# One core, four graph layers: one gathered neighbour fewer, one selected by products more, and a reordered seam between batches

## The chip, the cores and the metric

The kernel runs on one core of one Trainium2 chip. The metric is the device time of one execution in microseconds (us). A core has five engines that run their own instruction queues in order: PE (TensorE, matrix products into PSUM), DVE (VectorE), ACT (ScalarE), POOL (GpSimd) and SP (SyncE, which only issues DMAs here). They meet through semaphores.

## What is computed

Inputs are x (8 batches of 1024 nodes with 128 features, f32) and adj (8 x 1024 x 1024, int32, about 1.6% ones, symmetric, with ones on the diagonal). Four residual layers follow one another:

```python
h = jnp.maximum(_layernorm(x, axis=-1), 0.0)
x = x + _L0_gnn_ref(adj, h, L0_gnn_W, L0_gnn_b)   # layer 0
h = jnp.maximum(_layernorm(x, axis=-1), 0.0)
x = x + _L1_gnn_ref(h, adj, L1_gnn_W, L1_gnn_a)   # layer 1, one head, ELU
h = jnp.maximum(_layernorm(x, axis=-1), 0.0)
x = x + _L2_gnn_ref(h, adj, L2_gnn_W, L2_gnn_b, L2_gnn_a)   # layer 2, four heads
h = jnp.maximum(_layernorm(x, axis=-1), 0.0)
x = x + _L3_gnn_ref(h, adj, L3_gnn_W, L3_gnn_a)   # layer 3, one head
```

Layer 0 takes, for each node, the elementwise maximum over the features of its first 25 neighbours (by index), joins it to the node's own features and applies one weight matrix, bias and ReLU. Layers 1 to 3 are graph attention: scores from two vectors a, leaky ReLU, softmax over the neighbours, a weighted sum of the features; layer 1 applies ELU to the result.

## The kernel before

**Tiling.** A batch is 8 tiles of 128 nodes, in two halves of four tiles. The loop over batches is `turn`; each engine has its own. Beside layers 1 to 3 of batch b, the kernel prepares layer 0 of batch b+1, in steps that tables place by (layer, step): TURNS (transposing the mask), RANKS (rank of each neighbour by products on PE), CODES, LISTS (`list_sets`, the row indices for the gathers), MAXIMA (`take_maximum`), ONE_HOTS (`pick`) and UNIT_MAXIMA (`fold`). A layer's attention has 8 steps (layer 2: 16), one per tile of output; step i = -1 is what stands ahead of them.

**Layer 0's maximum** has two sources. The first FIRST = 23 neighbours (15 in batch 0) come by gathers: POOL issues one indirect DMA for each neighbour number and tile (`gather`, L467), 184 a batch, into three slots; `take_maximum` (L587, L591) reduces a slot on DVE and frees it. A table holds, for every group of four nodes, the maximum over each subset, so that one gathered row can stand for several neighbours. The last NP = 25 - FIRST = 2 of each half come by a *unit*: DVE makes a one-hot matrix from the ranks (`pick`, L623), PE multiplies it with the features split into three bf16 parts (`unit`, L1295, 24 products of 512 columns), and `fold` (L633, L636) takes the maximum into aggT. `join` (L645) puts the two sources together. With NP = 2, units 0 and 1 belong to half 0, units 2 and 3 to half 1: unit 0 runs at the start of layer 2, unit 1 after layer 2's score vectors are spread, units 2 and 3 at the same places of layer 3. Half 0 has two buffers for one-hots and half 1 too.

**The seam.** In `turn`, half 0 of layer 0's result is added (L875), its statistics taken (L488) and normed (`invert`, L494 to L510); then tile 7 is reduced, joined, multiplied (`sage_agg`, L1327), and half 1 is added, normed, and transposed (L1308). PE's rank products of tile pair 2 (L1268) stand between the halves; they write ps_acc and wait for half 0's L875. The bias and own-feature products of layer 0 (`sage_bias` L1333, `sage_h` L1327) are all done at step 7 of layer 3. DVE's last work of a turn is `list_sets` of tile 1 of the batch after next.

**A layer's start.** ACT writes the normed h (L1031), PE transposes it, ACT copies it to hT (`keep_turned`, L1082), PE makes eight feature products (L1416) and ACT copies each (L1113), all after both halves. Then the scores, three exponentials, and the split of the weighted features into three bf16 parts (L1127, L1134, L774). In layer 1 the three steps that split x into rows for the units stand between these: `part_high` (ACT, L1074), `part_remainder` (DVE, L650), `part_middle` (ACT, L1078), `part_last` (DVE, L657). SP's load of x waits for the last.

**ELU** (L822 to L861). For each pair of tiles DVE forms y, then min(y, 0), ACT its exponential, and DVE adds max(y, 0) and later exp - 1.

## Time and profile before

| | us |
|---|---|
| median of 3 runs | 2219.88 (2218.84 to 2220.26) |
| the profiled execution | 2216.77 |
| its span, first to last instruction | 2214.7 |

| engine | busy us | share of the span |
|---|---|---|
| PE | 1562.4 | 71% |
| DVE | 1606.8 | 73% |
| ACT | 1055.7 | 48% |
| POOL | 1537.7 | 69% |

No engine is busy all the time, and the mean granted clock of PE was 0.82 of full speed. POOL's figure leaves out the 0.30 us between two gathers. A row of a timeline gives the start, the time it covers, the engine, the line, the tiles, and in brackets the idle time before it and what ended that.

### The profile page before, as it was taken

How to read it: one execution, taken by the hardware profiler on the slowest of the kernel's cores; microseconds unless marked ns; L12 is line 12 of the kernel's file. 1: busy time of each engine (PE TensorE's matmuls, PEld its weight loads, DVE VectorE, ACT ScalarE, POOL GpSimd, SP SyncE). 2: the span in 40 equal slices, each digit the busy share in tenths (PEclk: the TensorE clock that was granted, in tenths of full speed). 3: DMA queues.
4: the chain of work that ended last, by engine and by line, in shares of the span. 5: the costliest groups of instructions: out<-in, count | busy, mean ns of one | idle time of the engine just before them, and what ended most of it. 6: DMA issues, size and time to landing. Idle time of an engine off the chain costs nothing.

```text
span 2214.7 us, 49247 instructions
## 1 busy us (share of the span) xinstructions
PE 1562.4 (71%) x20011; PEld 1218.8 (55%) x20053; DVE 1606.8 (73%) x4037; ACT 1055.7 (48%) x2129; POOL 1537.7 (69%) x1422
## 2 busy tenths in 40 slices
PE   3978568767687587776678586875687767773576
PEld 2434447555466366565476364664475654662475
DVE  4887787667877777857976778667777678765564
ACT  3232556434744446435554437434554356433553
POOL 4787777777877778777787777777777777771000
PEclk7989789777898698787897788976887788885897
DMA  6355422333223322343313432233223432220000
GB/s 206 107 195 186 96 69 41 78 89 88 52 58 89 87 70 54 68 93 83 68 45 79 92 84 52 60 90 95 60 54 77 90 77 48 56 58 12 1 3 10
DMA packets 94965, 167.15 MB, mean 75 GB/s; under 512 B 26514, under 2 KB 59924, under 8 KB 92692
## 3 DMA queue, kind: packets, MB, share of 16 engines
q0 software_dynamic: 45056, 92.36, 20.1%
q1 hardware_dynamic: 49684, 71.65, 10.0%
q8 instruction: 158, 2.59, 0.5%
q14 instruction: 67, 0.55, 0.1%
HBM read 142.94 MB, written 20.97 MB: 74 GB/s over the span
## 4 chain that ended last, share of the span: by engine, by line
PE 31%; DVE 28%; POOL 18%; issue 11%; ACT 9%; DMA 2%; SPq 1%; DVEq 0%; POOLq 0%; ACTq 0%
POOL gathered L467 18%; PE ps_acc L1470 8%; ACT edges L1092 4%; PE ps_acc L1295 3%; PE ps_s L1268 3%; PE ps_acc L1416 3%; DVE edges L698 3%; DVE edges L701 3%; PE ps_acc L1478 3%; PE ps_x L1380 2%; DVE edges L710 2%; DVE part L774 2%; DVE gathered L587 1%; PE ps_s L1295 1%; DVE edges L712 1%
## 5 line engine op out<-in xcount | busy, mean ns | idle before, releaser
L467 POOL DMA_INDIRECT gathered<-h_table,index x1408 | 1535.2, 1090 | 464.6 <-issue 426.4
L1470 PE MATMUL ps_acc<-part,edges 128*128 128x129 bf16 x6144 | 448.2, 237 | 190.9 <-DVE edges L701 190.9
L1470 PEld LDWEIGHTS ps_acc<-part,edges 128*128 128x128 bf16 x6144 | 407.8, 106 | 223.7 <-issue 151.7
L1478 PE MATMUL ps_acc<-part,edges 128*128 128x66 bf16 x6144 | 310.0, 198 | 122.5 <-DVE edges L710 115.7
L1154 ACT ACTIVATE cols<-ps_acc,t_neg 128x33 f32<-128x33 f32 (+1 forms) x384 | 127.3, 338 | 554.2 <-PE ps_acc L1470 380.5
L1478 PEld LDWEIGHTS ps_acc<-part,edges 128*128 128x128 bf16 x6144 | 273.3, 101 | 140.4 <-issue 123.5
L1483 PE MATMUL ps_acc<-npart,mask 128*128 128x66 bf16 x3072 | 274.1, 201 | 0.4 <-issue 0.4
L1092 ACT ACTIVATE edges<-ps_x,s_steep 128x1024 bf16<-128x1024 f32 x224 | 236.0, 1119 | 58.1 <-PE ps_x L1380 44.3
L1031 ACT ACTIVATE h<-xc,shift,rstd 128x128 f32<-128x128 f32 x192 | 79.0, 483 | 214.5 <-DVE shift L510 214.5
L587 DVE TENSOR_TENSOR gathered<-gathered 128x1408 f32<-128x1408 f32 (+3 forms) x128 | 158.3, 1237 | 29.1 <-DMA gathered<-h_table,index 26.9
L1483 PEld LDWEIGHTS ps_acc<-npart,mask 128*128 128x128 bf16 x3072 | 170.9, 101 | 0.5 <-issue 0.5
L710 DVE TENSOR_TENSOR edges<-edges,mask 128x1024 bf16<-128x1024 bf16 x224 | 143.8, 688 | 32.4 <-ACT edges L1092 31.1
L815 DVE TENSOR_TENSOR cols<-cols 128x258 f32<-128x258 f32 (+1 forms) x128 | 45.9, 359 | 141.6 <-ACT cols L1154 125.7
L1308 PE MATMUL ps_x<-ident,h 128*128 128x128 f32 x256 | 65.4, 326 | 105.7 <-ACT h L1031 103.1
L1092 ACT ACTIVATE edges<-ps_s,s_steep 128x1024 bf16<-128x1024 f32 x128 | 137.8, 1208 | 0.0
L1154 ACT ACTIVATE cols<-ps_acc,t_pos 128x33 f32<-128x33 f32 (+1 forms) x384 | 126.9, 337 | 0.0
L1295 PE MATMUL ps_s<-edges,h_part 128*128 128x512 bf16 x483 | 124.1, 420 | 3.1 <-issue 2.7
L1268 PE MATMUL ps_s<-near,minus_one 128*128 128x256 bf16 x700 | 110.1, 291 | 1.8 <-ACT ranks L1065 1.8
L1308 PEld LDWEIGHTS ps_x<-ident,h 128*128 128x128 f32 x256 | 34.9, 147 | 134.5 <-issue 110.0
L1048 ACT ACTIVATE near<-ps_mask 128x1024 bf16<-128x1024 bf16 x64 | 66.0, 1031 | 86.9 <-PE ps_mask L1256 83.6
L1416 PE MATMUL ps_acc<-wr,hT 128*128 128x131 f32 (+1 forms) x384 | 98.2, 401 | 10.7 <-ACT wh L1113 9.2
L1268 PE MATMUL ps_s<-near,before 128*128 128x256 bf16 x200 | 59.6, 302 | 50.8 <-issue 44.0
(162 smaller groups left out, 2704.0 us busy)
## 6 DMA issues: line engine op xcount, KB each, us to landing
adj_in<-in_adj_dram SPq DMA_DIRECT2D x64, 512.0 KB
gathered<-h_table,index POOLq DMA_INDIRECT x1408
h_table<-edges SPq DMA_DIRECT2D x16, 1024.0 KB, 6.4
edges<-in_x_dram SPq DMA_DIRECT2D x8, 512.0 KB, 5.3
x_next<-h_table SPq DMA_DIRECT2D x32, 128.0 KB
h<-h_table SPq DMA_DIRECT2D x32, 128.0 KB, 3.2
x_next<-in_x_dram SPq DMA_DIRECT2D x8, 512.0 KB
out_dram<-xc SPq DMA_DIRECT2D x16, 256.0 KB, 2.9
```

Of the source, the lines that this page charges most:

```text
L467: nc.gpsimd.indirect_dma_start(out=gathered[:, t % SLOTS, k * C:(k + 1) * C], out_offset=None, in_=rows, in_offset=bass.IndirectOffsetOnAx ...
L587: step(nc.vector.tensor_tensor(rows[:, 0:pairs, :], rows[:, 0:pairs, :], rows[:, left - pairs:left, :], ALU.max))
L710: ins = nc.vector.tensor_tensor(edges[:, g, t, :], edges[:, g, t, :], mask[:, t, :], ALU.min)
L1092: nc.scalar.activation(edges[:, g, t, :], s1_row(k).rearrange("p a n -> p (a n)"), ACT.Relu, bias=s2_steep[:, at:at + 1], scale=STEEP).the ...
L1154: ins = nc.scalar.activation(halves[:, i % 4, s, g * D1:(g + 1) * D1], acc[:, g, s, :], ACT.Copy, scale=e[:, at:at + 1])
L1268: ins = nc.tensor.matmul(dst[:, r % 2, j % 2 * 2 * P:(j % 2 + 1) * 2 * P].rearrange("p (t n) -> p t n", t=2), minus_one[:, 0:1].to_broadca ...
L1295: ins = nc.tensor.matmul(unit_bank(b, u), h0_part[:, k, j, :], one_hot(b, half, u)[:, j, :], start=(j == k == 0), stop=(j == T - 1 and k = ...
L1308: ins = nc.tensor.transpose(ps_x[:, half, t % 4 * P:(t % 4 + 1) * P], src[:, t, :], ident[:, :])
L1416: nc.tensor.matmul(o, hT[:, t * P:(t + 1) * P], wr[layer][:, :], start=True, stop=True)\
L1470: ins = nc.tensor.matmul(acc[:, side * D1:(side + 1) * D1], edges[:, 2 * side, j, t * P:(t + 1) * P], part[:, k, at:at + D1], start=(j == ...
L1478: nc.tensor.matmul(acc[:, g * 2 * D1:(g + 1) * 2 * D1], edges[:, g0 + g, j, t * P:(t + 1) * P], part[:, k, at:at + 2 * D1], start=(j == g ...
L1483: ins = nc.tensor.matmul(acc_v[:, :, 1, :], mask[:, j, t * P:(t + 1) * P], npart[:, k, at:at + HG * D1].rearrange("p (h d) -> p h d", h=HG ...
```

## The change

FIRST goes from 23 to 22 and so NP from 2 to 3: 22 rows are gathered and three neighbours of each half selected (units 0 to 2 and 3 to 5). Unit 2 follows unit 1 in layer 2, unit 5 follows unit 4 in layer 3 after fold 3. Besides:

- the seam: `sage_bias` and `sage_h` are split by halves, half 1's now behind half 0's features in the next turn; the ranks wait for ACT's last use of ps_acc instead of L875, and ACT keeps two of the four ahead of the norm; `list_sets` of tile 1 moves behind half 0's norm;
- the features: each half's four products and copies directly follow that half's transposes, and in layers 2 and 3 the first unit; on ACT, half 0's copies stand ahead of the norm of half 1;
- the split rows: the four steps move into steps 0, 2, 3 and 4 of layer 1, and SP's load of x behind two more adj loads;
- the norm: the shift of the inverse root's seed is folded into the multiplication by -0.5;
- the ELU: exp is taken of y itself and min(exp(y), 1) is added; the missing -1 is made up in layer 0's bias and its ReLU (max with -1).

```diff
-FIRST = 23
+FIRST = 22
...
+    PART_HIGH, PART_REST, PART_MIDDLE, PART_LAST = (1, 0), (1, 2), (1, 3), (1, 4)
...
-    ONE_HOTS = {(1, 5): 0, (2, -1): 1, (2, 10): 2, (2, 12): 3}
-    UNIT_MAXIMA = {(2, -1): 0, (3, 0): 3}
+    ONE_HOTS = {(1, 5): (0,), (2, -1): (1, 2), (2, 10): (3,), (2, 12): (4,), (3, -1): (5,)}
+    UNIT_MAXIMA = {(2, -1): 0, (3, 0): 4, (3, 1): 5}
...
-        unit_out = [ps_s[:, 0, :], ps_acc[:, 1, :], ps_s[:, 0, :], ps_s[:, 1, :]]
+        unit_out = [ps_s[:, 0, :], ps_acc[:, 0, :], ps_acc[:, 1, :], ps_s[:, 0, :], ps_s[:, 1, :], ps_s[:, 0, :]]
...
-                        if t == EARLY + 3:
+                        if t == EARLY + 5:
                             load_x(b + 1)
...
-                step(nc.vector.tensor_scalar(q.bitcast(I32), v.bitcast(I32), 1, None, ALU.logical_shift_right))
-                step.settle()
-                step(nc.vector.tensor_scalar(r.bitcast(I32), q.bitcast(I32), -1.0, float(RSQRT_SEED),
+                step(nc.vector.tensor_scalar(r.bitcast(I32), v.bitcast(I32), -0.5, float(RSQRT_SEED),
                                              ALU.mult, ALU.add))
...
-                    fold(b + 1, NP - 1)
+                    fold(b + 1, 1)
+                    fold(b + 1, 2)
...
-                        step(nc.vector.tensor_tensor(y[:, :, :], numer[:, :, 0:D],
-                                                     rden[:, :, 0:1].to_broadcast([P, 2, D]), ALU.mult))
-                        step.settle()
-
-                        nc.vector.tensor_scalar(y_neg[:, :, :], y[:, :, :], 0.0, None, ALU.min)\
-                          .then_inc(y_neg_ready, 1)
+                        nc.vector.tensor_tensor(y[:, :, :], numer[:, :, 0:D], rden[:, :, 0:1].to_broadcast([P, 2, D]),
+                                                ALU.mult).then_inc(y_ready, 1)
+                        dve.wait_ge(y_ready, b * (T // 2) + i // 2 + 1)
...
                     if half:
+                        if more and b:
+                            list_sets(b + 1, 1)
                         take_maximum(b, T - 1)
                         join(b, 1)
...
-                for at in ahead(b, T + 1, more2) if more else []:
-                    list_sets(*at)
...
                 if layer == 1:
+                    if more:
+                        for r in (0, 1):
+                            keep_rank(b + 1, 2, r, ps_acc)
                     act.wait_ge(norm_ready, b * 6 + 3)
                     norm(xc, h, 0, range(T // 2))
                     if more:
-                        for r in range(4):
+                        for r in (2, 3):
                             keep_rank(b + 1, 2, r, ps_acc)
                 keep_turned(b, layer, 0, hT)
+                keep_features(b, layer, 0)
                 act.wait_ge(norm_ready, b * 6 + 2 * layer + 2)
                 norm(xc, h, 0, range(T // 2, T))
                 keep_turned(b, layer, 1, hT)
-                if more and layer == 1:
-                    part_high(b + 1)
...
+                keep_features(b, layer, 1)
...
+            def features(b, layer, half):
+
+                WW = C + 3 * HEADS[layer]
+                for t in range(half * T // 2, (half + 1) * T // 2):
+                    n = b * 24 + 8 * (layer - 1) + t
+                    if t % 4 == 0:
+                        pe.wait_ge(turned_sb, b * 8 + 2 * layer + 1 + half)
+                    if t >= 2:
+
+                        pe.wait_ge(wh_sb, n - 1)
+                    elif layer > 1:
+
+                        pe.wait_ge(acc_used, b * NA + A0[layer] + t - 1)
+                    nc.tensor.matmul(ps_w[t % 2][:, 0:WW], hT[:, t * P:(t + 1) * P], wr[layer][:, :],
+                                     start=True, stop=True).then_inc(wh_ps, 1)
...
+                    turn_features(b, layer, 0, h, b * (3 * T) + (B + layer - 1) * T)
+                    if more:
+                        make_codes(b + 1, 5 if layer == 2 else 7)
+
+                        pe.wait_ge(rank_kept, 2 * (b + 1) * T + 12 if layer == 2 else 2 * (b + 2) * T)
+                        unit(b + 1, 0 if layer == 2 else NP)
+                    features(b, layer, 0)
...
                     pe.wait_ge(wh_sb, b * 24 + 16)
-                    unit(b + 1, NP - 1)
+                    unit(b + 1, 1)
+                    unit(b + 1, 2)
                 if more and layer == 3:
-                    unit(b + 1, NP + 1)
+                    unit(b + 1, 4)
+
+                    pe.wait_ge(unit_used, units(b + 1, 4))
+                    unit(b + 1, 5)
...
-                        sage_bias()
-                        sage_h(b + 1)
+                        sage_bias(0)
+                        sage_h(b + 1, 0)
...
-
-                    pe.wait_ge(sage_used, 2 * b + 1)
+                if b:
+
+                    pe.wait_ge(acc_used, b * NA)
+                else:
+                    pe.wait_ge(unit_used, NU_0)
+                if more:
                     for r in range(4):
                         rank(b + 1, 2, r, ps_acc)
                 turn_features(b, 1, 0, h, b * (3 * T) + B * T)
+                if more:
+
+                    pe.wait_ge(rank_kept, 2 * (b + 1) * T + 8)
+                features(b, 1, 0)
+                sage_bias(1)
+                sage_h(b, 1)
                 sage_agg(b, 1)
```

## Rows read from the trace of the kernel before

**Rows 1.** The page: the chain's shares by engine, and two costly groups.

```profile
PE 31%; DVE 28%; POOL 18%; issue 11%; ACT 9%; DMA 2%; SPq 1%; DVEq 0%; POOLq 0%; ACTq 0%
...
L467 POOL DMA_INDIRECT gathered<-h_table,index x1408 | 1535.2, 1090 | 464.6 <-issue 426.4
...
L1154 ACT ACTIVATE cols<-ps_acc,t_neg 128x33 f32<-128x33 f32 (+1 forms) x384 | 127.3, 338 | 554.2 <-PE ps_acc L1470 380.5
```

**Rows 2.** Busy time by stretch, from L875 of half 1 to the next.

```profile
core 0: us, PE busy (x) PEld busy (x) DVE busy (x) ACT busy (x) POOL busy (x), PEclk, DMA share, GB/s
...
1502.30:1758.30 256.00, 183.56 (x2453) 147.07 (x2457) 192.13 (x476) 128.37 (x258) 199.01 (x185) 0.81 0.33 73
1758.30:2014.90 256.60, 172.66 (x2334) 137.75 (x2337) 184.57 (x453) 115.56 (x241) 191.15 (x176) 0.80 0.27 61
2014.90:2214.70 199.80, 125.41 (x2021) 106.78 (x2021) 113.79 (x325) 99.48 (x217) 0.00 (x0) 0.77 0.01 4
```

**Rows 3.** Timelines of POOL and DVE where gathers and maxima meet.

```profile
1616.88 1.27 POOL L467 DMA_INDIRECT gathered<-h_table,index  x1 [1.21 <-DVE agg L591]
...
1745.35 0.94 POOL L467 DMA_INDIRECT gathered<-h_table,index  x1 [0.30 <-issue]
...
1493.74 2.62 DVE L587 TENSOR_TENSOR gathered<-gathered 128x1408 f32<-128x1408 f32 x2 [1.88 <-DMA gathered<-h_table,index]
...
2006.68 2.62 DVE L587 TENSOR_TENSOR gathered<-gathered 128x1408 f32<-128x1408 f32 x2 [11.02 <-DMA gathered<-h_table,index]
```

**Rows 4.** Timelines of POOL and DVE at a one-hot.

```profile
1396.60 1.82 POOL L467 DMA_INDIRECT gathered<-h_table,index  x1 [0.30 <-issue]
...
1396.40 1.21 DVE L623 TENSOR_SCALAR edges<-ranks 128x4096 bf16<-128x4096 f16 x1
```

**Rows 5.** Timeline of PE before and in the seam.

```profile
1474.49 2.05 PE L1333 MATMUL ps_s<-b_row,one 1*128 1x128 f32 x16
...
1488.02 0.39 PE L1268 MATMUL ps_acc<-near,before 128*128 128x256 bf16 x1 [5.09 <-DVE xc L875]
...
1499.66 0.60 PE L1322 MATMUL ps_x<-ident,agg 128*128 128x128 f32 x4
```

**Rows 6.** Timeline of DVE in the seam.

```profile
1483.79 0.42 DVE L553 SCALAR_TENSOR_TENSOR codes<-ps_small,code_base 128x256 f32<-128x256 f32 x1
...
1487.27 0.68 DVE L875 SCALAR_TENSOR_TENSOR xc<-ps_s,x_next 128x512 f32<-128x512 f32 x1
...
1500.37 0.69 DVE L645 TENSOR_TENSOR aggT<-aggT,ps_x 128x512 f32<-128x512 f32 x1 [2.52 <-PE ps_x L1322]
1502.30 0.69 DVE L875 SCALAR_TENSOR_TENSOR xc<-ps_s,x_next 128x512 f32<-128x512 f32 x1 [1.25 <-PE ps_s L1327]
```

**Rows 7.** Timelines of ACT and DVE at the start of layer 1.

```profile
1510.79 0.44 ACT L1113 ACTIVATE wh<-ps_acc 128x131 f32<-128x131 f32 x2
...
1514.81 0.28 ACT L1113 ACTIVATE wh<-ps_acc 128x131 f32<-128x131 f32 x1 [0.16 <-PE ps_acc L1416]
...
1519.18 1.05 ACT L1078 ACTIVATE h_part<-x_next 128x1024 bf16<-128x1024 f32 x1
...
1525.79 1.22 DVE L657 TENSOR_TENSOR h_part<-x_next,h_part 128x1024 bf16<-128x1024 f32 x1
```

**Rows 8.** Timelines of PE and ACT at the start of layer 2.

```profile
1572.46 7.50 PE L1295 MATMUL ps_s<-edges,h_part 128*128 128x512 bf16 x23 [0.22 <-issue]
...
1588.76 5.13 PE L1295 MATMUL ps_acc<-edges,h_part 128*128 128x512 bf16 x23 [0.16 <-issue]
...
1607.86 0.49 PE L1478 MATMUL ps_acc<-part,edges 128*128 128x66 bf16 x6 [13.52 <-DVE edges L710]
...
1578.59 1.65 ACT L1031 ACTIVATE h<-xc,shift,rstd 128x128 f32<-128x128 f32 x4 [3.63 <-DVE shift L510]
...
1583.86 0.53 ACT L1113 ACTIVATE wh<-ps_acc 128x140 f32<-128x140 f32 x2 [0.36 <-PE ps_acc L1416]
```

**Rows 9.** Timelines of ACT and PE at the start of layer 3.

```profile
1674.04 1.65 ACT L1031 ACTIVATE h<-xc,shift,rstd 128x128 f32<-128x128 f32 x4 [7.70 <-DVE shift L510]
...
1694.66 0.81 PE L1470 MATMUL ps_acc<-part,edges 128*128 128x129 bf16 x6 [4.24 <-DVE edges L701]
```

**Rows 10.** Busy time and PE's granted clock during layer 3's first products.

```profile
1694.50:1706.00 11.50, 6.76 (x52) 4.94 (x53) 11.26 (x18) 4.05 (x6) 9.06 (x9) 0.50 0.35 97
```

More of the change, by code:

```diff
@@ L914, in weights @@
             def weights():
+                dve.wait_ge(weights_in, 16 * (11 + 2 * HM))
+                step(nc.vector.tensor_scalar(b0_row[:, :], b0_row[:, :], -1.0, None, ALU.add))
+                step.settle()
                 for n, l in enumerate((1, 3, 2)):
@@ L1117, in attention @@
                 rough_edges(b, k, range(0, 2))
-                if more and layer == 1:
-                    part_middle(b + 1)
                 act.wait_ge(exp_in_ready, b * 6 + 2 * layer)
@@ L1176, in turn @@
                                     keep_rank(*at, r, ps_s)
+                        if more and (layer, i) == PART_HIGH:
+                            part_high(b + 1)
+                        if more and (layer, i) == PART_MIDDLE:
+                            part_middle(b + 1)
                         scale_halves(b, layer, i)
@@ L1419, in attention @@
                     if more and g:
[L1421 removed]
+                        pe.wait_ge(unit_used, units(b + 1, 1))
                     spread_s1(g)
```

85 lines of the change are left out of this document (32 added, 53 removed).

## The prediction

> **What bounds the kernel now.** I read the page first (busy shares, the chain of work), then the busy times by stretch, one stretch per batch, then the timelines of DVE, PE, ACT and POOL around the seam between two batches and around the start of each layer. All times below are those of the profiled execution.
>
> The page's chain gives no owner: PE 31%, DVE 28%, POOL 18%, and POOL's gathers cost 1090 ns each, 1408 times, with 426.4 us of issue time between them, that is (1535.2 + 426.4) / 1408 = 1.39 us a gather [rows 1]. The stretches from one L875 of half 1 to the next are 256.00 us in the middle of the run, 256.60 us for the last full one, and 199.80 us for the last batch, in which POOL does nothing [rows 2]. So seven periods and a tail count, and the question is what sets 256.
>
> Two loops are almost equally long. POOL issues 184 gathers a batch. It stands still once, 1.21 us, at 1616.88, where tile 4 waits for a slot that the maximum of tile 1 (the reduction at L591, in layer 2) frees [rows 3]: its own loop is 256.0 - 1.2 = 254.8 us. DVE waits 1.88 us for the last gather of the batch before the maximum of tile 7 (1493.74), yet that wait is covered: PE transposes the maxima only at 1499.66, behind its own rank products, while DVE had them ready at 1493.74 + 2.62 + 1.5 = 1497.9, so the next step (L645, 1500.37) would not have been earlier [rows 3, 5, 6]. So in the middle of the run the computing chain sets 256, with gathers 1.2 us behind it. In the last full period gathers win: DVE stands 11.02 us before 2006.68 [rows 3].
>
> There is a third loop through both: maximum of tile 7, half 1 of the seam, layer 1, start of layer 2, maximum of tile 1, then gathers of tiles 4 to 7. Whatever shortens only one side helps only until the other is reached.
>
> **The change, part by part, for one middle period.**
>
> *Gathers.* 8 fewer a batch. How much is one worth? Most take 0.95 us plus 0.30 between, 1.25 in all [rows 3, 4]. 184 x 1.25 = 230, so about 25 us of the 254.8 are long ones. The gather at 1396.60 took 1.82 us while DVE ran the one-hot of 1.21 us (L623, 1396.40) [rows 4]. If the extra time belongs to DVE's operations and not to the gathers, 8 fewer give 8 x 1.25 = 10.0; if it scales, 254.8 / 23 = 11.1. I take 10.0, since the long ones stand beside DVE's. Two more one-hots a batch at 1.82 - 0.95 = 0.87 less what they replace: +1.5. POOL's loop: 254.8 - 10.0 + 1.5 = 246.3 (bounds 243.7 and 248).
>
> The Trainium skill's "SBUF — State Buffer", Who interferes with whom, says that DVE's tensor_scalar and copies can hold ports that GpSimd needs to write its descriptors, and block it for the whole instruction. By that rule the one-hots lengthen a gather as the row shows, and 10.0 is the price and not 11.1.
>
> *Seam.* (a) Layer 3's last tile waits for 16 bias products (2.05) and 16 feature products (as much); half of both, less overlap, is 2.0 [rows 5]. (b) list_sets of tile 1 stood between the last residual add and L875: 1483.79 to 1487.27, 3.5 us [rows 6]; it now stands after the norm of half 0, where DVE waited 1.88 us anyway, and with (a) also L875 of half 0 comes earlier. (c) the rank products no longer wait for L875; they did for 5.09 us [rows 5]. After the last residual add: L875, statistics and norm 4.4, list_sets 3.5, maximum 4.1 (12.0), transposes 0.6, join 0.8, eight products 1.2 and handovers: L875 of half 1 at +14.7. PE's side: ranks, transposes, four feature products, 16 small ones: done at +11.7 at 2.4 GHz and +13.7 where part of it runs at 1.2 GHz, which makes +16.4. Before: 1502.30 - 1483.87 = 18.4 [rows 6]. So (b) and (c) save 2.0 to 3.7.
>
> *Layer 1's start.* Four of eight feature products are done in the seam. Eight copies ran from 1510.79 to 1515.09, the end of the last [rows 7]; four instead of eight save 2.2. part_high (L1074) leaves ACT's queue here but overlapped the first product, so it is in the 2.2. part_middle (L1078, 1.05) stood ahead of the exponentials: 0.95. part_last (L657, 1.22) stood ahead of the last split on DVE: 1.1 [rows 7]. Norm one step shorter: 0.2. Sum 4.4. All three row splits go to steps 0, 2, 3 and 4 of layer 1, where ACT waits long for PE's products (554.2 us idle before L1154 over the run [rows 1]) and DVE for ACT's: nothing, and 1.2 each if that cover is gone. The x load moves behind part_last and lands in 200 us of room.
>
> *ELU.* The minimum (0.30 with its settle 0.33) is off DVE. It counts at pair 1 (PE waits there for the near mask), pair 2 and the last; with the norms, about 0.9 by the index list that gates unit 0, and 1.4 by the norm.
>
> *Layer 2's start: a loss.* ACT's queue now has the four feature copies of half 0 ahead of the norm of half 1, and PE does those features only after unit 0, which ends at 1579.96. Before, h came at 1578.59, and the last copy at 1584.38, 4.4 after the unit [rows 8]. Now, after the unit: features and copies 1.9, h 1.65, transposes 0.4, copy 0.6, features and copies 1.9 = 6.4. Loss 2.0.
>
> *Third neighbour.* Layer 2: unit 2 follows unit 1 (5.13 us at 2.4 GHz) and both end by 1599, PE's next work starts at 1607.86 after 13.52 us of waiting [rows 8]: hidden; only its fold costs DVE 0.6. Layer 3: unit 5 waits for fold 3 (1692.05), ends near 1697.2; PE's products for j = 0 to 3 catch up before the edges of j = 4 at 1701.0: hidden, since before PE had 4.24 us idle and then waited for DVE at each j [rows 9, 10]. At 1.2 GHz a unit would take twice 5.13, 10.3 us; unit 5 would then end at 1702.4 and cost about 2. The one-hot at the start of layer 3 lies in DVE's wait for the feature copies of 3.4 us.
>
> *Layer 3's start.* PE has unit 3 behind it and stands idle when h comes (1674.04 [rows 9], its features half a us later), so here half 0's features are free: 1.4 to 2.1. Late layer 2: DVE-bound, 0.5 less (norms, shorter maximum).
>
> **Sums.** Computing chain: 256.0 - 2.0 - (2.0 to 3.7) - 4.4 - 0.9 + 2.0 + 0.6 - 0.5 - (1.4 to 2.1) = 245.7 to 247.4. Through both: gathers 4 to 7 were 129.4 (1616.88 to the end of the last, 1746.3) and are 129.4 - 5.0 + 0.8 = 125.2; landing 3.4; the rest of the 256.0, from the maximum of tile 7 to that of tile 1, was 123.2, less 1.8 covered wait, less 4.4 + 0.9 - 2.0 - 0.6 = 2.7, is 118.7: 247.3. POOL alone 246.3. The longest counts: 247.5.
>
> Seven periods: the first 7.7 less, the second (which held one gather of 7.2 us) 7.8 less, four at 8.5, the last 7.5 less, and the first seam 2.7 less: 59.7. Tail: in each of three layers the features save 1.2 to 1.6 (4.3), norms and ELU 1.3: 5.6. Span 2214.7 - 65.3 = 2149.4, and 2.1 around it: 2151.5. The profiled execution was 3.1 below the median of the runs shown, so I forecast 2155 us for the median.
>
> **Rivals.** *A is the forecast.* *B: the computing chain turns out 252 a period.* For: layer 2's new order on ACT, and PE's clock: while layer 3's first products wait for DVE it is granted 0.50 (1.2 GHz) [rows 10]. The seam gives nothing beyond 2.0, units run at 1.2 GHz. Then 7 x 4 = 28 less plus 5: 2187. *C: gathers and chain both lighter*: extra time scales with the count, and unit 5, run just before, keeps PE at 2.4 GHz in layer 3's first tiles, now at 0.50 [rows 10], some 2 us. Then 244 a period, 2155 - 24 = 2131. *D: slower.* The units stand on PE's path. One mechanism: PE's order. If unit 2 and unit 5 both ended after the edges were ready, each at 1.2 GHz, 20.5 us a batch come in against the 8.5 that the rest saves: +12 a period, 2220 + 84 = 2304; it decides from 8.5 uncovered us on. Against: 13.52 us idle in layer 2. *E: nothing moves*: about 8.5 of it uncovered, 2216 to 2224.
>
> **How the numbers follow.** A 0.52 (2146 to 2166), B 0.25, C 0.15, D 0.05, E 0.03. Range 2131 to 2190. A measurement of this kernel can tell 0.2% from no change. Faster 0.92, same 0.03, slower 0.05.
>
> **What would show it.** Stretches from L875 to L875 of 247.5; POOL's stop before tile 4 at 1 to 3 us; unit 2 and 5 with PE still waiting after them; ACT's h of layer 2's half 1 behind four copies, about 2 us after the unit; list_sets behind half 0's norm; gathers beside one-hots still near 1.8 us. Wrong if POOL stands still for over 4 us a batch (chain is the bound) or DVE waits over 4 us at tile 7 (gathers are).

## The result, and the profile after

| | before | after |
|---|---|---|
| median of 4 runs each, us | 2219.36 (2214.49 to 2220.26) | 2178.19 (2176.58 to 2184.1) |
| the profiled execution | 2216.77 | 2178.25 |
| its span | 2214.7 | 2176.2 |
| PE, DVE, ACT, POOL busy | 1562, 1607, 1056, 1538 | 1634, 1610, 1057, 1492 |

The ratio is 0.9823, with a 95% interval of 0.9811 to 0.9834: 1.8% faster, 41 us by the medians. The forecast was 2155. The sign and the range held, but 2178 lies above the 2146 to 2166 that the forecast gave as its main case: the gain was 41 us where 65 were forecast, and that gap is what the experiments are about.

From the page of the kernel after: the chain's shares by engine, and the groups of the gathers and of ScalarE's reads of the accumulators.

```profile
PE 31%; DVE 28%; POOL 18%; issue 10%; ACT 9%; DMA 2%; SPq 1%; DVEq 0%; POOLq 0%; ACTq 0%
...
L468 POOL DMA_INDIRECT gathered<-h_table,index x1352 | 1489.9, 1102 | 471.7 <-issue 409.3
...
L1158 ACT ACTIVATE cols<-ps_acc,t_neg 128x33 f32<-128x33 f32 (+1 forms) x384 | 126.9, 337 | 498.1 <-PE ps_acc L1479 325.4
```

The shares are those of before [rows 1]: the kernel is still bound by a loop through several engines. There are 56 gathers fewer, and the time that POOL waits for something other than its own issue went up, from 38 to 62 us (464.6 - 426.4 and 471.7 - 409.3). So POOL alone did not become the bound. ScalarE still waits long ahead of its reads of the accumulators, 498.1 us for 554.2.

Busy time by stretch of the kernel after, from the L874 of half 1 (the old L875) to the next; the columns are those of [rows 2].

```profile
723.34:972.48 249.14, 191.72 (x2501) 149.84 (x2505) 192.55 (x470) 128.65 (x258) 191.08 (x177) 0.85 0.30 73
972.48:1224.71 252.23, 193.68 (x2501) 150.21 (x2505) 192.01 (x470) 128.65 (x258) 191.11 (x176) 0.84 0.28 72
1224.71:1474.86 250.15, 193.09 (x2501) 151.00 (x2505) 192.75 (x471) 128.51 (x258) 194.35 (x177) 0.85 0.29 73
1474.86:1726.46 251.60, 192.96 (x2501) 150.06 (x2505) 192.38 (x471) 128.56 (x258) 190.35 (x176) 0.84 0.29 72
1726.46:1976.10 249.64, 182.75 (x2381) 141.28 (x2385) 185.38 (x447) 115.83 (x241) 186.06 (x168) 0.83 0.25 61
1976.10:2176.20 200.10, 127.69 (x2013) 106.15 (x2013) 112.27 (x316) 98.30 (x213) 0.00 (x0) 0.76 0.02 4
```

Seven periods average 250.52 us ((1976.10 - 222.47) / 7) where they averaged 255.95 before: 38.0 us. The stretch ahead of them is 0.8 shorter, the tail 0.3 longer (200.10 against 199.80 [rows 2]). That is the 38.5 us between the spans. The periods now swing between 249.1 and 252.2, where before they lay between 255.1 and 256.5.

Timeline of POOL in the kernel after, where tile 4 waits for the slot that the maximum of tile 1 frees, in two successive batches.

```profile
1336.13 1.39 POOL L468 DMA_INDIRECT gathered<-h_table,index  x1 [2.31 <-DVE agg L590]
...
1588.60 1.31 POOL L468 DMA_INDIRECT gathered<-h_table,index  x1 [8.08 <-DVE agg L590]
```

At the same place it was 1.21 us before [rows 3]. In both stretches tile 4 starts only when the maximum of tile 1 is done, at +111.4 or +113.7 behind L874, gathers 4 to 7 take 126.4 or 126.8 (to 1462.5 and 1715.4), and the maximum of tile 7 follows as soon as its rows have landed: this is the loop through both sides.

All seven batches: POOL stops before tile 4 for 2.3 us in three of them and for 4.4, 8.1, 8.1 and 10.6 us in the others. In the three long periods (251.2, 252.2 and 251.6) DVE then also waits 4.7 to 4.8 us for the rows of tile 7, so neither side alone is the bound there. In the three short ones (249.7, 249.1 and 250.2) it waits only 0.3 to 1.3 us, and PE's queue ends last in the seam, by 0.6 to 1.0 us. In the last period DVE waits 11.6 us.

Timeline of DVE in the seam of the kernel after, and of PE in the same seam.

```profile
1457.29 0.61 DVE L835 SCALAR_TENSOR_TENSOR xc<-cols,rden,xc 128x128 f32<-128x128 f32 x2
1457.82 0.68 DVE L874 SCALAR_TENSOR_TENSOR xc<-ps_s,x_next 128x512 f32<-128x512 f32 x1
...
1466.04 2.48 DVE L586 TENSOR_TENSOR gathered<-gathered 128x1408 f32<-128x1408 f32 x2 [0.33 <-DMA gathered<-h_table,index]
1468.55 1.46 DVE L590 TENSOR_REDUCE agg<-gathered 128x128 f32<-128x768 f32 x1
1472.00 0.69 DVE L644 TENSOR_TENSOR aggT<-aggT,ps_x 128x512 f32<-128x512 f32 x1 [1.99 <-PE ps_x L1330]
1474.86 0.69 DVE L874 SCALAR_TENSOR_TENSOR xc<-ps_s,x_next 128x512 f32<-128x512 f32 x1 [2.17 <-PE ps_s L1335]
```

```profile
1466.96 2.07 PE L1341 MATMUL ps_s<-b_row,one 1*128 1x128 f32 x8
1468.96 2.08 PE L1335 MATMUL ps_s<-w_sb,hT 128*128 128x128 f32 x8
1470.83 1.06 PE L1330 MATMUL ps_x<-ident,agg 128*128 128x128 f32 x4
1472.74 2.08 PE L1335 MATMUL ps_s<-w_sb,aggT 128*128 128x128 f32 x8 [0.85 <-DVE aggT L644]
```

The maximum ends at 1470.01 and the bias step starts at 1474.86, 4.85 us later, where the forecast had 2.7; over the seven full periods it is 4.1 to 5.1. Eight small products take 2.08 us; before, sixteen took 2.05 [rows 5]. TensorE works this part of the seam at 1.2 GHz (granted clock 0.50 from 1468 to 1474), and two groups of such products still stand between the maximum and its transposes.

### The profile page after: what moved, and what is told of

The parts are those of the page before. It is cut to its first block, busy times and chain, and to the rows that moved or that the text cites. A ratio compares the mean times of both kernels' runs of the same rounds, so it can differ in the third digit from the quotient of the medians.

```text
span 2176.2 us, 49853 instructions
## 1 busy us (share of the span) xinstructions
PE 1633.7 (75%) x20347; PEld 1242.4 (57%) x20389; DVE 1610.1 (74%) x3984; ACT 1056.7 (49%) x2129; POOL 1492.4 (69%) x1366
## 4 chain that ended last, share of the span: by engine, by line
PE 31%; DVE 28%; POOL 18%; issue 10%; ACT 9%; DMA 2%; SPq 1%; DVEq 0%; POOLq 0%; ACTq 0%
POOL gathered L468 18%; PE ps_acc L1479 8%; ACT edges L1092 3%; PE ps_acc L1303 3%; PE ps_s L1276 3%; PE ps_x L1403 3%; DVE edges L701 3%; DVE edges L704 3%; PE ps_acc L1393 3%; PE ps_acc L1487 3%; DVE part L773 2%; PE ps_s L1303 2%; DVE edges L713 2%; DVE gathered L586 2%; DVE edges L715 2%
## 5 line engine op out<-in xcount | busy, mean ns | idle before, releaser
L468 POOL DMA_INDIRECT gathered<-h_table,index x1352 | 1489.9, 1102 | 471.7 <-issue 409.3
L1479 PE MATMUL ps_acc<-part,edges 128*128 128x129 bf16 x6144 | 420.3, 230 | 138.3 <-DVE edges L704 137.8
L1479 PEld LDWEIGHTS ps_acc<-part,edges 128*128 128x128 bf16 x6144 | 387.7, 102 | 162.2 <-issue 101.1
L1158 ACT ACTIVATE cols<-ps_acc,t_neg 128x33 f32<-128x33 f32 (+1 forms) x384 | 126.9, 337 | 498.1 <-PE ps_acc L1479 325.4
L1487 PEld LDWEIGHTS ps_acc<-part,edges 128*128 128x128 bf16 x6144 | 272.1, 101 | 109.3 <-DVE aggT L635 65.4
L1092 ACT ACTIVATE edges<-ps_x,s_steep 128x1024 bf16<-128x1024 f32 x224 | 235.8, 1119 | 74.6 <-PE ps_x L1403 67.6
L1303 PE MATMUL ps_s<-edges,h_part 128*128 128x512 bf16 x651 | 162.4, 411 | 18.0 <-DVE aggT L632 14.8
L586 DVE TENSOR_TENSOR gathered<-gathered 128x1408 f32<-128x1408 f32 (+3 forms) x128 | 150.9, 1179 | 30.6 <-DMA gathered<-h_table,index 28.4
L1303 PEld LDWEIGHTS ps_s<-edges,h_part 128*128 128x128 bf16 x672 | 68.0, 104 | 105.0 <-issue 24.6
L1158 ACT ACTIVATE cols<-ps_acc,t_pos 128x33 f32<-128x33 f32 (+1 forms) x384 | 126.4, 336 | 0.0
L1316 PE MATMUL ps_x<-ident,h 128*128 128x128 f32 x256 | 72.9, 336 | 65.5 <-ACT h L1031 61.5
L1393 PE MATMUL ps_acc<-wr,hT 128*128 128x131 f32 (+1 forms) x384 | 93.6, 389 | 30.0 <-ACT hT L1082 26.9
L1099 ACT ACTIVATE wh<-ps_acc 128x131 f32<-128x131 f32 (+1 forms) x192 | 51.9, 282 | 125.2 <-PE ps_acc L1393 125.0
```

The costliest lines, as they stand in the source:

```text
L468: nc.gpsimd.indirect_dma_start(out=gathered[:, t % SLOTS, k * C:(k + 1) * C], out_offset=None, in_=rows, in_offset=bass.IndirectOffsetOnAx ...
L586: step(nc.vector.tensor_tensor(rows[:, 0:pairs, :], rows[:, 0:pairs, :], rows[:, left - pairs:left, :], ALU.max))
L1092: nc.scalar.activation(edges[:, g, t, :], s1_row(k).rearrange("p a n -> p (a n)"), ACT.Relu, bias=s2_steep[:, at:at + 1], scale=STEEP).the ...
L1158: ins = nc.scalar.activation(halves[:, i % 4, s, g * D1:(g + 1) * D1], acc[:, g, s, :], ACT.Copy, scale=e[:, at:at + 1])
L1303: ins = nc.tensor.matmul(unit_bank(b, u), h0_part[:, k, j, :], one_hot(b, half, u)[:, j, :], start=(j == k == 0), stop=(j == T - 1 and k = ...
L1393: nc.tensor.matmul(ps_w[t % 2][:, 0:WW], hT[:, t * P:(t + 1) * P], wr[layer][:, :], start=True, stop=True).then_inc(wh_ps, 1)
```

## The experiments

The letters in this section are not those of the prediction. Theory A: the loop through both sides sets the changed kernel, the computing chain set the old one. Rival B: the computing chain alone sets both. Rival C: the gathers alone set both. In the diffs below the starting point is the changed kernel unless another is named. Each run's ratio is to the kernel before on the same chip (2217.7 us beside the first four runs, 2235.7 beside the next three, 2219.9 and 2220.8 beside the last two groups); because of this spread the argument leans on the periods of the profiles. The changed kernel itself was not run beside the next three. The runs that leave out neighbours are single runs.

**The change in two halves: the new order with 23 rows and two neighbours, and the old order with 22 and three.** The tables of one-hots, units and folds go with the counts. Of the first:

```diff
-FIRST = 22
+FIRST = 23
```

> The new order alone: 23 rows gathered and two neighbours selected, as before the change, with the seam, the features, the split rows, the norm and the ELU in their new order. Theory A (the period is set by the loop through both sides: maximum of tile 1, gathers 4 to 7, maximum of tile 7, seam, layer 1): gathers of tiles 4 to 7 take 129.4 us again instead of 126.7, and POOL's own loop is 254.8, so the periods are 254 to 255.5, some 8 us over the run less than before: 2208 to 2214. Rival B (the computing chain alone sets the changed kernel's 250.6): the periods stay near 250, 2170 to 2180.

> The other half alone: 22 rows gathered and three neighbours selected in the old order. Theory A (before the change the computing chain sets 256): periods of 256.0 plus the fold of 0.6, less what the clock gives in layer 3, 255 to 257, so 2212 to 2226 in all. Rival C (gathers set the old period): periods near 249, 2165 to 2175.

New order with 23 and 2: 2200.52 us, ratio 0.9923 (0.9898 to 0.9949). Old order with 22 and 3: 2213.79 us, ratio 0.9981 (0.9972 to 0.9991). One full stretch of each, busy times as above; first the new order alone:

```profile
1239.05:1492.45 253.40, 187.19 (x2457) 148.98 (x2457) 190.09 (x466) 128.78 (x258) 196.42 (x185) 0.81 0.32 74
```

and the count alone:

```profile
1245.16:1501.06 255.90, 193.40 (x2505) 150.10 (x2505) 194.43 (x480) 128.37 (x258) 190.71 (x177) 0.84 0.31 71
```

The halves give 17 and 4 us and together 41. Eight gathers fewer are worth nothing while the computing chain holds 256, so C falls; the 4 us are the last full period, 253.0 for 256.5. The new order with 23 rows was 7.5 us below the 2208 to 2214 that A expected: its period ends 4.1 us behind the maximum of tile 7 in all seven seams, and DVE had waited 4.6 us or more for the rows each time (4.63 us before 1484.23). So it is the gathers' side that holds it, as A says, but at a mean of 253.6 and not at 254 to 255.5. POOL's own loop, its stops taken off, was 253.0 us on average here and not the 254.8 that A had carried over.

The two halves also show which of them slowed the seam's products. PE, the new order alone and then the count alone:

```profile
1490.34 2.08 PE L1334 MATMUL ps_s<-w_sb,aggT 128*128 128x128 f32 x8 [0.85 <-DVE aggT L644]
```

```profile
1499.86 1.16 PE L1328 MATMUL ps_s<-w_sb,aggT 128*128 128x128 f32 x8 [0.85 <-DVE aggT L645]
```

In the new order the eight products take 2.08 us in all seven seams that end a full period, with 23 rows as with 22; in the old order they take 1.16 in all but the last of them.

**The gathers taken out of the way, after and before.**

```diff
-                for k in range(FIRST_0 if b == 0 else FIRST):
+                for k in range(FIRST_0 if b == 0 else 18):
```

> The changed kernel with 18 of the 22 gathers of each tile from batch 1 on (the maximum still reads 22 places, so part of the neighbours is missing from the output). POOL gets 40 us a batch lighter and can't be the bound. Theory A: the period falls from 250.6 to the computing chain's own 245 to 248, and DVE no longer waits before the maximum of tile 7. Rival B (chain is the bound already): the period stays within 1 of 250.6.

> The kernel before with 18 of the 23 gathers of each tile from batch 1 on (the maximum still reads 23 places, so part of the neighbours is missing from the output). Theory A: its computing chain sets 256, so the periods stay at 254.5 to 256 and only the last full one, where gathers were late, gets about 11 shorter. Rival C (gathers set it): periods below 250.

One run of each: 2164.94 and 2208.82 us. A stretch of the changed kernel with 18 gathers:

```profile
1222.23:1471.39 249.16, 193.76 (x2505) 150.19 (x2505) 192.32 (x471) 128.58 (x258) 158.24 (x144) 0.84 0.24 65
```

and of the kernel before with 18:

```profile
1250.44:1506.44 256.00, 184.94 (x2457) 148.21 (x2457) 191.37 (x476) 128.47 (x258) 157.18 (x145) 0.81 0.23 63
1762.45:2005.36 242.91, 171.72 (x2337) 136.72 (x2337) 183.87 (x454) 115.59 (x241) 138.92 (x128) 0.81 0.19 51
```

Before: the computing chain alone gives 256.00 in the middle, to the hundredth of what it was with all gathers, and only the last full period, in which gathers had won, falls by much, 13.6. After: 249.16 to 249.20 in the five middle periods, no swing; the first is 248.45 and the last 242.46. That is 1.4 below the mean of the changed kernel's five middle periods (250.6), neither the 3 to 6 that A expected nor within 1 as B did. So the forecast of the computing chain (245.7 to 247.4) was too low by 1.8 to 3.5, and in the changed kernel the two chains lie within 1.4 us. Where the chain lost time is seen at layer 2's first product, changed kernel and kernel before, both with 18 gathers:

```profile
1327.44 0.49 PE L1489 MATMUL ps_acc<-part,edges 128*128 128x66 bf16 x6 [9.09 <-DVE edges L713]
```

```profile
1356.31 0.49 PE L1480 MATMUL ps_acc<-part,edges 128*128 128x66 bf16 x6 [13.47 <-DVE edges L710]
```

That is +105.2 behind the bias step (1222.23) and +105.9 (1250.44): 0.7 sooner, where the forecast's terms up to there made 2.7. The seam, from the last residual add of layer 3 to the bias step, is 17.9 us for 19.1, so 1.2 came back where 2.0 to 3.7 were forecast. PE in the changed kernel's seam:

```profile
1463.49 2.07 PE L1343 MATMUL ps_s<-b_row,one 1*128 1x128 f32 x8
1465.49 2.08 PE L1337 MATMUL ps_s<-w_sb,hT 128*128 128x128 f32 x8
1467.36 1.06 PE L1332 MATMUL ps_x<-ident,agg 128*128 128x128 f32 x4
```

The maximum was ready at 1465.33, and its transposes waited 2.0 us behind sixteen small products at 1.2 GHz.

**The added units.**

```diff
+                short = not is_first(b) and u % 3 == 2
-                for j in range(T):
-                    for k in range(3):
+                for j in range(1 if short else T):
+                    for k in range(1 if short else 3):
```

> The changed kernel with one of 24 products left in the third of the three units of each half (batches from the second on), so two of a period's six units are nearly free of work on TensorE; their one hots, folds and waits stay. The output lacks these neighbours. If the added unit lies beside other work, as the forecast has it, a middle period stays within 1 us of 250.6 (or grows, where TensorE, left idle, is granted 1.2 GHz for longer). Rival (the added units are paid in full, some 5 to 8 us each at the rates of the first unit): period 240 to 246.

One run: 2185.95 us, mean period 251.44 ((1983.90 - 223.82) / 7), so not shorter. It is 0.9 above the changed kernel's profile shown and 0.4 above a second one (251.03, see the control below), which is no clear difference. A stretch, and then the wait for layer 2's edges that covers unit 2:

```profile
1229.43:1481.90 252.47, 187.93 (x2455) 148.54 (x2459) 193.04 (x470) 128.79 (x258) 192.27 (x177) 0.80 0.31 72
```

The wait, in PE's timeline:

```profile
1584.23 0.49 PE L1488 MATMUL ps_acc<-part,edges 128*128 128x66 bf16 x6 [14.11 <-DVE edges L713]
```

In the changed kernel this wait is still 9.17 us behind units 1 and 2 (1579.84). Unit 5 there, and PE's next wait for edges:

```profile
1661.07 7.04 PE L1303 MATMUL ps_s<-edges,h_part 128*128 128x512 bf16 x24 [2.12 <-DVE aggT L632]
...
1671.32 0.52 PE L1479 MATMUL ps_acc<-part,edges 128*128 128x129 bf16 x6 [0.73 <-DVE edges L704]
```

Unit 5 does end behind the first edges, but PE has caught up with DVE at 1671.32. So both units are hidden, as forecast. With their work gone TensorE waits 14.11 us in layer 2, and the granted clock of the stretch is 0.80 instead of 0.85; a cost of the units of some tenths could hide behind that lower clock.

**Two moves: the seam's products early, and the norm ahead of the copies in layer 2.**

```diff
+                sage_bias(1)
+                sage_h(b, 1)
                 turn_features(b, 1, 0, h, b * (3 * T) + B * T)
...
                 features(b, 1, 0)
-                sage_bias(1)
-                sage_h(b, 1)
```

> The changed kernel with one move on TensorE's queue: in the seam the eight products of half 1 that need no maximum (bias and own features, two groups of 2.08 us each at 1.2 GHz) stand before half 0's transposes and features instead of behind them, in the stretch where TensorE waits for half 0's normalised rows. Theory A (loop through the gathers and the computing chain lie within 2 us of each other, and both end in these products): a middle period falls by 0.8 to 1.9 us, to 248.7 to 249.8, the run to 2165 to 2172. Rival: the maximum of tile 7 is what is waited for in every period, the products are hidden: period within 0.3 of 250.6, run within 2 us of 2178.

```diff
                 keep_turned(b, layer, 0, hT)
-                keep_features(b, layer, 0)
+                if layer != 2:
+                    keep_features(b, layer, 0)
                 act.wait_ge(norm_ready, b * 6 + 2 * layer + 2)
                 norm(xc, h, 0, range(T // 2, T))
+                if layer == 2:
+                    keep_features(b, layer, 0)
```

> The changed kernel with one move on ScalarE's queue: in layer 2 the norm's application to half 1 stands before the copies of half 0's features. If the wait of those copies behind the unit (4.4 to 5.9 us) is what holds back layer 2, the start of its products falls from about +105 to about +103 after the half 1 bias step of the seam, the maximum of tile 1 ends 2 us sooner, gathers 4 to 7 start sooner by as much, and a middle period falls by 1 to 2 us (run 2164 to 2172). Rival (the norm of half 1 is not late for anyone, or the copies of half 0 become the late ones): within 0.5 us per period, run 2175 to 2182.

The first: 2178.53 us, ratio 0.9757 (0.9733 to 0.978), mean period 250.4. No gain on the changed kernel that its own spread (see the control below) would show, so here the rival was right. The second: 2167.27 us, ratio 0.9698 (0.9679 to 0.9717), mean period 248.95: 1.6 less, as expected. Both readings set absolute times of different comparisons side by side; the ratios, to a kernel before that ran slower here, are 0.7% and 1.3% below the changed kernel's 0.9823. Seam of the first, DVE:

```profile
1465.00 2.48 DVE L586 TENSOR_TENSOR gathered<-gathered 128x1408 f32<-128x1408 f32 x2 [4.98 <-DMA gathered<-h_table,index]
...
1473.09 0.69 DVE L874 SCALAR_TENSOR_TENSOR xc<-ps_s,x_next 128x512 f32<-128x512 f32 x1 [2.17 <-PE ps_s L1335]
```

The period ends 4.1 behind the maximum (1468.97) in all seven seams, where three of the changed kernel's ended 4.7 to 5.1 behind it. DVE's 4.98 us are those of a long period, as in the changed kernel. So the move takes PE's queue out of the loop's end, 0.6 to 1.0 us in three seams, and the mean period does not show it: the short periods are 248.7 to 250.2, hardly less, and the last period has become a long one (251.6 for 249.6). Start of layer 2 with the second move, ACT:

```profile
1539.50 1.65 ACT L1031 ACTIVATE h<-xc,shift,rstd 128x128 f32<-128x128 f32 x4 [3.44 <-DVE shift L509]
```

h stands at +70.8 behind L874 (1468.73), where the changed kernel has it at +74.6 (1549.48 - 1474.86), behind copies that waited 5.90 us for PE. That shortens the part of the loop that both sides share.

**The changed kernel again, both moves together, and TensorE kept busy.**

> The changed kernel once more, beside the next two on one chip, since the kernel before took 2217 us in one comparison and 2236 us in another. Every theory: 2175 to 2186 us and a mean middle period of 250.2 to 251. If it comes out above that, the absolute times of different comparisons cannot be set against each other to better than that difference.

> The changed kernel with the two moves of before together: in the seam half 1's bias and own features ahead of half 0's transposes, and in layer 2 the norm of half 1 ahead of the copies of half 0's features. Theory A (after the first move the seam ends a fixed 4.2 us behind the maximum of tile 7, and the second brings gathers 4 to 7 forward by up to 2 us): periods of 248.3 to 248.9, run 2161 to 2167. Rival (with the second move the two chains are both at 249, and the seam's products are not late in either): no gain on the 2167 of the second move alone, 2166 to 2170.

The last of these starts from the kernel with both moves. keep_busy(n) writes n products into a bank of PSUM that nobody reads; beside the calls shown it stands twice more in every batch (2 products ahead of half 1's features, 30 ahead of layer 1's first product) and in the last one ahead of the transposes of layers 2 and 3 (10):

```diff
+                for _ in range(n):
+                    nc.tensor.matmul(bank.rearrange("p (t n) -> p t n", t=4), ident_bf[:, :],
+                                     ident_bf[:, :].unsqueeze(1).to_broadcast([P, 4, P]), start=True, stop=True)
...
+                keep_busy(28)
                 sage_agg(b, 1)
+                keep_busy(20)
...
                     turn_agg(b, 1)
+                    keep_busy(3)
...
+                if not more:
+                    keep_busy(70 if layer == 2 else 36)
```

> The kernel with both moves, and products of 512 columns whose results nobody reads on TensorE wherever it waits around the start of layer 1 (28 and 20 in the seam, 3 between transposes and product of the aggregate, 2 before the features, 30 ahead of the first products) and in the last batch also at the start of layers 2 and 3 (10, 2, and 36 or 70). They bring nothing but activity. Theory of the clock (the seam's rest of 4.2 us where 2.7 was forecast, layer 1's late start and the tail's missing gain are TensorE at 1.2 GHz after idle stretches): rest behind the maximum of tile 7 2.6 to 3.2 us, layer 1's products from +20.5 to +22.5 instead of +23.7, periods 246.3 to 247.8 with the gathers' own 246.8 as the next bound, tail 3 to 6 us shorter, run 2140 to 2156. Rival (these stages wait for VectorE and ScalarE, TensorE's rate does not matter, or the added products get in the way): 2163 or more.

The changed kernel: 2183.21 us (2175.36 to 2184.75), ratio 0.9825 (0.9799 to 0.9851), mean period 251.0, as before within its own spread. Both moves: 2156.88 us, ratio 0.9717 (0.9701 to 0.9733), mean period 247.25. That is 26 us below the changed kernel beside it and 4 below what was expected. Singly the moves gave 0.1 and 1.6 us a period, together 3.3, much as with the two halves of the change. This sets periods of two comparisons side by side; by the ratios the moves would be 0.7% and 1.3% singly and 1.1% together, so for the moves it is not shown.

Kept busy: 2155.66 us, ratio 0.9703 (0.9684 to 0.9722), within the noise no better than both moves alone and at the upper end of what the clock theory allows; periods from 243.9 to 249.2, mean 247.3. DVE and PE in one of its seams show what happened:

```profile
1457.05 1.46 DVE L590 TENSOR_REDUCE agg<-gathered 128x128 f32<-128x768 f32 x1
1463.55 0.69 DVE L644 TENSOR_TENSOR aggT<-aggT,ps_x 128x512 f32<-128x512 f32 x1 [5.04 <-PE ps_x L1339]
```

```profile
1455.14 7.87 PE L1313 MATMUL ps_mask<-ident_bf 128*128 128x512 bf16 x28
1462.84 0.60 PE L1339 MATMUL ps_x<-ident,agg 128*128 128x128 f32 x4
1463.28 0.81 PE L1313 MATMUL ps_mask<-ident_bf 128*128 128x512 bf16 x3
1464.29 1.16 PE L1344 MATMUL ps_s<-w_sb,aggT 128*128 128x128 f32 x8 [0.20 <-DVE aggT L644]
```

The clock is back (transposes 0.60 and eight products 1.16, where both moves alone have 1.11 and 2.08 in all seven seams; layer 1's products start at +21.0 to +21.5, where they have +22.6 to +23.7), and 28 filler products were too many: they ended at 1463.01, 4.5 us after the maximum (1458.51), and ate what the clock gave.

**Ten instead of 28, with 22 and with 18 gathers.**

```diff
-                keep_busy(28)
+                keep_busy(10)
```

> The kernel kept busy, with 10 instead of 28 of its unread products between half 0's features and the transposes of the aggregate. With 28 the maximum of tile 7 had ended at 1458.51 and the products at 1463.00 (rest 7 us behind the maximum instead of 2.7). Theory of the clock: without that the computing chain lies under the gathers' 246.8, so the period is theirs: 246.5 to 247.3 in every middle period, first seam back at 221 to 223, tail 198 as with 28, run 2147 to 2153. Rival (10 products do not keep 2.4 GHz until a maximum that now waits for its gathers, so the rest is back at 4.1): periods 247.5 to 248.5, run 2154 to 2160.

> The same with 18 instead of 22 gathers for each tile of the batches from the second on (the output lacks those neighbours), which takes the gathers out of the way and leaves the computing chain. The changed kernel without its gathers had periods of 249.15. Theory: TensorE at 2.4 GHz around the start of layer 1 and the two moves take 4 to 6 us off this chain: periods 243 to 245, under the gathers' 246.8. Rival (the chain is what held 247 to 248 in the kernel with both moves): 246.5 or more.

2139.43 us, ratio 0.9621 (0.9592 to 0.965), and one run with 18 gathers: 2118.93 us. Two lines of the page of the first, the chain and the gathers; two of its stretches; and the start of tile 4 at 1560.2, which waited for nothing:

```profile
POOL 58%; issue 18%; PE 10%; DVE 8%; ACT 4%; DMA 2%; SPq 1%; POOLq 0%; DVEq 0%; ACTq 0%
...
L468 POOL DMA_INDIRECT gathered<-h_table,index x1352 | 1482.4, 1096 | 445.6 <-issue 410.5
```

```profile
1451.54:1697.04 245.50, 202.23 (x2571) 152.53 (x2570) 192.90 (x470) 128.54 (x258) 192.17 (x176) 0.90 0.32 74
...
1942.62:2139.52 196.90, 159.88 (x2201) 119.14 (x2199) 112.28 (x316) 97.84 (x213) 0.00 (x0) 0.90 0.02 4
```

```profile
1560.19 0.94 POOL L468 DMA_INDIRECT gathered<-h_table,index  x1 [0.30 <-issue]
```

A stretch with 18 gathers, in which POOL stands 27.96 us before tile 4:

```profile
1436.72:1679.06 242.34, 198.37 (x2571) 151.01 (x2570) 192.75 (x471) 128.52 (x258) 157.17 (x145) 0.91 0.25 67
```

POOL and its issue now hold 76% of the chain; six of the seven periods have no stop of POOL at all, and their mean, 245.7, is the gathers' own time. The computing chain alone is 242.34, 6.8 less than in the changed kernel; no run with 18 gathers has the two moves without the fillers, so how much of this is the clock stays open. The rival is half right: in this seam ten fillers did not hold the clock until the maximum (period ends 2.9 to 4.2 behind it), but that no longer decides. Against this the stretch ahead of the first full period grew from 221.6 to 224.5 (227.2 with 28 fillers). In the seam that ends it PE's queue is last and TensorE is fast without help (eight products in 1.16), so the fillers only stand in the way: the bias step comes 7.0 us behind the maximum with both moves alone, 9.2 with 10 fillers and 13.3 with 28. This version takes 2.1% less than the changed kernel (0.9621 against 0.9823 and 0.9825), the fastest of all.

## Why the forecast's gain was too large

The forecast named what sets the period, a loop through both sides, and in the three long periods the runs bear it out; in the three short ones the computing chain is level with it. Its own signs of being wrong were met all the same: POOL stood for over 4 us in four of seven batches, and DVE waited over 4 us at tile 7 in four of seven seams. The two come together in the long periods, which is what a loop through both does when it is longer than either side; the forecast had the three lengths within 2 us of each other. The kind of bound was right, and its length was not. These are the terms.

**Right.** The computing chain set 256 before (256.00 with 18 gathers too). POOL's own loop: forecast 246.3, bounds 243.7 to 248; measured, where nothing stops it, 245.4 and 0.3 between batches, 245.7. The stop before tile 4 in three of seven batches: 2.3 us for 1 to 3. Units 2 and 5 hidden: the period did not fall when their work was taken out. `list_sets` stands behind half 0's norm (1462.12). Gathers beside a one-hot took 1.7 us on average in the two middle periods, for 1.8. The loss at layer 2's start in the short periods: from the end of unit 0 to the last feature copy 4.4 us before [rows 8], now 6.2, so 1.8 lost for 2.0 forecast; in the long ones it is 7.1, so 2.7. Layer 1 with its ELU: the scales of half 1 are ready at +70.8 where h stood at +76.3 before [rows 8], 5.5 sooner for 5.8 forecast; at its start the products come 3.6 sooner (+23.7 for +27.3) for 4.4.

**Mis-sized: half 1 of the seam.** The loop's sum took 2.7 us from the end of the maximum of tile 7 to the bias step (transposes 0.6, join 0.8, products 1.2). It is 4.1 to 5.1. At 2.4 GHz it is indeed 2.7 (2.75 in six seams of the last run, 18 gathers); the changed kernel runs it at 1.2 GHz. The forecast gave PE's slower rate to the estimate of PE's side (+16.4, measured 1474.86 - 1457.90 = +16.96) but left it out of the loop's sum. Before, the seam's transposes of the maxima took 0.60 [rows 5], so the rows used came from a state of the clock that the change itself ended, and by its order, not its count: the new order with 23 rows has 2.08 us for the eight products, the old order with 22 has 1.16. In the old order PE's rank products ran without a pause from 1494.17 up to the transposes; in the new one they are done early, and TensorE waits 1.48 and 1.20 us between what follows. The kernel before had one seam in which the gathers were last, and its rows show the slower size: the maximum at 2006.68 ends at about 2010.8, and the stretch ends at 2014.90 [rows 2, 3], 4.1 us later and not 2.7. Granted clock (0.70 and 0.50, behind the five busy times) in the changed kernel from the end of the ranks to the bias step, and in the 10 us after:

```profile
1461.40:1474.86 13.46, 9.64 (x40) 7.69 (x40) 8.53 (x20) 4.11 (x11) 10.39 (x10) 0.70 0.35 55
...
1474.86:1484.86 10.00, 4.17 (x21) 3.19 (x22) 8.28 (x33) 3.23 (x9) 7.68 (x8) 0.50 0.54 158
```

The Trainium skill's "TensorE: Matmul & The Clock Gate", HAM oscillation, describes a matrix kernel whose TensorE waits for data between its bursts, is throttled in each wait and starts each next burst at half clock. By that account the products behind the seam's waits run at half rate, and the trace agrees: 2.08 us for eight small products in the seam of the changed kernel, 1.16 where TensorE was kept busy.

**Mis-sized: gathers 4 to 7.** Forecast 129.4 - 5.0 + 0.8 = 125.2, measured 126.4 and 126.8. The count alone, in the old order, gives 125.5, so the price of a gather was right and the new order adds the rest. For the whole batch the order matters as well: POOL's own loop, its stops taken off, falls by 10.5 us in the old order (254.87 to 244.33 on average) and by 7.5 in the new (253.02 to 245.52), for 8.5 forecast. What in the new order lengthens the 22-row gathers is not shown.

Together: 247.3 + 1.2 (gathers) + 1.5 (the rest of the loop, from the tile 7 maximum to that of tile 1, 120.2 for 118.7) + 0.1 (landing) = 250.1, the period at 1224.71. In the longer periods the rest is larger, 121.8 in the one that starts at 1474.86, where TensorE recovers its clock later in layer 2: unit 0 took 7.68 us there, against 6.25 in the one at 1224.71, and layer 2's first product came at +105.0 against +102.6. That is the swing. POOL's stop is 8.08 us there. It is close to the mechanism of the prediction's rival B (ACT's order in layer 2 and PE's clock). The mean of 250.5 lies nearer to B's 252 than to 247.5; at 0.25 the forecast gave B too little weight.

**A slip in the sum.** With the larger saving at both places (3.7 and 2.1) the computing chain's terms add up to 245.0 and not to 245.7. It changes nothing in the forecast, since the upper end, 247.4, was used.

**Wrong: the tail.** Forecast 5.6 less, measured 0.3 more. The features came sooner, by 1.4, 0.7 and 1.2 us in the three layers (from h of half 1 to the spread of the scores; 3.3 for 4.3 forecast), and the way from there to the layer's first attention product grew by 0.9, 1.7 and 1.8 (4.4): PE gave it back in the next product. Layer 2's start in the last batch, before:

```profile
2080.08 4.14 PE L1416 MATMUL ps_acc<-wr,hT 128*128 128x140 f32 x16
2084.05 1.88 PE L1380 MATMUL ps_x<-hT,wr 128*128 128x512 f32 x4
```

after:

```profile
2041.30 2.51 PE L1393 MATMUL ps_acc<-wr,hT 128*128 128x140 f32 x8 [0.69 <-ACT hT L1082]
2043.60 3.62 PE L1403 MATMUL ps_x<-hT,wr 128*128 128x512 f32 x4
```

Before, TensorE had worked through sixteen products and was granted 2.4 GHz when the spread came (1.00 from 2084 to 2088); after, it waits 0.69 us, works through eight and is granted 1.2 (0.50 from 2043.60 to 2047.02). So the spread takes 3.62 instead of 1.88. Layers 1 and 3 show the same 3.62, for 2.78 and 1.88. The forecast took the features' saving as free of effect on what follows. Kept busy, the tail is 198.0 and 196.9 instead of the 201.2 of the kernel with both moves: 3 to 4 us come back, which bears the cause out, though not all of the 5.9.

**Too large: the first seam**, 0.8 for 2.7. Its eight small products took 1.16 us after as before, so this is not the clock: PE's queue comes to the transposes at 219.82, 4.3 us behind the maximum (215.47). So of the 26.8 us missing in the span, 19.0 are the periods (2.7 each), 5.9 the tail, 1.9 the first seam. The median missed by only 23: the forecast added 3.1 us by which the profiled execution had lain below the median before, and after there was no such gap (2178.25 and 2178.19). That part is luck.

The parts of the new order (seam, features, split rows, norm, ELU) were not run one by one, so their single prices rest on the timelines.

## What to carry to other kernels

Where two chains share a stretch, cut the shared stretch first: what shortens one side alone stops at the other (17 and 4 us alone, 41 together). Before adding up a chain, write beside each TensorE term which clock its row was measured at, and look among the rows for one taken after a wait like the one that the change brings; here such a row stood in the last seam. Taking products off the path can slow the products behind them by as much (3.3 us saved and 4.4 lost in the tail). Filler products are a probe for that; here 28 that ended 4.5 us behind the operand gave nothing, and 10 in the same place gave 1.8 us a period.

## What was not expected of the hardware

- Less work on TensorE did not make the kernel faster: with 46 of 48 products of two units out, the granted clock of a period fell from 0.85 to 0.80, and the mean period was 251.4 us, for 250.5 and 251.0 in two profiles of the changed kernel.
- Unread products made it faster: 65 more a period took the kernel with both moves from a ratio of 0.9717 to 0.9621 and its mean period from 247.25 to 245.45 us, at a mean granted clock of 0.90 instead of 0.84. The two ratios come from different comparisons, and 1.0% is little more than such comparisons differ by (last point). The added products did not lengthen the gathers (1096 ns each against 1102).
- Gathers are lengthened by more than one-hots: in the changed kernel from 972.48 to 1474.86 the 12 that ran beside a one-hot (L622, tensor_scalar) took 1.69 us on average, and the 24 beside the maximum's tensor_tensor (L586) 1.46 and up to 2.24, where one by itself takes 0.94.
- The kernel before gave 2217 to 2236 us as median in different comparisons, 0.8% apart. The changed kernel gave 2178 and 2183, but was not run in the comparison with 2236. So two ratios from different comparisons are not comparable to better than that.
